# Shifted copies of x split into 112, 15 and 1 rows, a narrower wait for the v products, and a new order table, in an eight-core transformer kernel

## The edit

Three things are changed.

1. `shift_x` makes its main copy in two transfers instead of one: 112 rows and 15 rows (`SPREAD = 112`), then the one row of the tile before as until now. The counts that the readers wait for rise from 32 to 48 (`moves`).
2. The first product of v in a pass waits for the split of the first two pieces of wqkv alone (columns 768 to 1535 in both halves of the rows, which hold all of v) instead of all four. The first product of q or k waits for all four.
3. The table `ORDER` and the banks are new throughout, for all five engines.

The diff without most of the tables:

```diff
+SPREAD = 112
...
     "SP": (
-        "KS RT.0~1 X.0~7 KE WD.0~1 XN.0 WD.2 XN.1 WD.3 XN.2~5 WD.4~5 XN.6 WD.6 XN.7 WD.7~8 KP RT.2 WD.9~11 RT.3 WD.12 KT "
...
+        "RT.0~1 X.0~2 KS X.3~6 KE X.7 WD.0~2 XN.0~1 WD.3 XN.2~3 WD.4~5 XN.4~5 WD.6~7 XN.6 KP XN.7 RT.2 WD.8~10 RT.3 WD.11 "
...
     "PE": (
-        "H.0~1 A1.0.0~2 H.2 A1.1.2 A1.2.2 A1.1.0~1 H.3 A2.0.0~1 A1.3.2 S.0.0~3 A1.2.0~1 H.4 A2.1.0 M.0 A2.1.1 A1.3.0 "
...
+        "H.0~1 A1.0.2 A1.1.2 A1.0.0~1 H.2 A1.2.2 A1.1.0~1 H.3 A1.3.2 A2.0.0~1 S.0.0~3 A1.2.0~1 A2.1.0~1 M.0 H.4 S.1.0~3 "
...
 
         def moves(n):
 
-            return (32 if tile_of(n) else 16) * (pass_of(n) + 1)
+            return (48 if tile_of(n) else 32) * (pass_of(n) + 1)
...
                 def shift_x(t, arrived):
-                    sp.dma_start(x_shift[1:P, t, :], x_tok[0:P - 1, t, P:D]).then_inc(arrived[t], 16)
+
+                    for a, b in ((1, SPREAD + 1), (SPREAD + 1, P)):
+                        sp.dma_start(x_shift[a:b, t, :], x_tok[a - 1:b - 1, t, P:D]).then_inc(arrived[t], 16)
                     if t > 0:
                         sp.dma_start(x_shift[0:1, t, :], x_tok[P - 1:P, t - 1, P:D]).then_inc(arrived[t], 16)
...
                     if stage == "A1":
                         g = at[1]
-                        if fresh(seen, ("qkv", pass_of(n))):
-                            eng.wait_ge(piece_split_sem, piece_split.last(pieces_of(pass_of(n), "qkv")))
+                        if fresh(seen, ("qkv", pass_of(n), g == 2)):
+                            eng.wait_ge(piece_split_sem, piece_split.last(pieces_of(pass_of(n), "qkv")[0:KD if g == 2 else 2 * KD]))
```

More of the change, by code:

```diff
@@ L196 @@
 WORK_BANKS = (
-    "0123401243012430142301424301343102410214031401240132041401324021341301413401320431341204120302410231023102341023"
-    "4102413024103241032410324103240312403214032043203124304130241302413421340210340342013420132401340340120123410242"
-    "0420132014302301420302140241023041024321430243012413214304032140324103241302413024134012340124301243102431423042"
-    "3104231042310423104323014230142304214230130130103103103103142031421034210213402130241302413012434012340123401234"
-    "0124301243012430124012013420413123041204120041204120412041204120412041204120412041204120412041201201201201421402"
-    "3140234102341024132421432041320413412034103204132041302130421301240124013240312430124302143021430214302143021432"
-    "0143201432014321421023143102431032410132402041320431341203412034213421034120431240312403124032140321403214032140"
-    "32140321"
+    "0123401234102103421034210123401231410234102342134201204024302430141143142314230430320213402304210314013402102314"
+    "0213402134201342031402134021341032034120342103021304213042310423104213043014302143021430124132432140310243024130"
+    "1423014230142301420134201204323042132103142031234012340124301243014230142301423014230142301423012430214304201324"
+    "0132401324013240134120340134201420142014201420134204210321403213402143021431024313241324132413241203142031420314"
+    "2031420314203142314023102341304213421342130424013240132401324013240132401324013240132401324013240132413241324401"
+    "3240132401324012431021042312031421034210342410324103204312031432104324103241023410231403214032104321042310432014"
+    "3201320423143210432104321042310432104312023021034213043210421320134203412034102340123423420134012340123410234102"
+    "34102341"
 )
```

## The computation

```python
x = x + 0.5 * ffn(layernorm(x))        # ffn: two of the layers below
x = x + attn(layernorm(x))             # causal, 16 heads, q and k rms-normed, rope
x = x + 0.5 * ffn(layernorm(x))

def _layer(x, wqkv, qs, ksc, wo, lg, lb, w1, b1, w2, b2):
    h = shift_token(x)                 # columns 128..255 are those of the token before
    q, k, v = split(h @ wqkv, 3)       # 8 heads of 64
    q, k = rotary_xpos(l2norm(q) * qs, l2norm(k) * ksc)
    o = local_attention(q, k, v)       # windows of 128, own block and the one before
    x = x + o @ wo
    h = layernorm(shift_token(x)) * lg + lb
    a, g = split(h @ w1 + b1, 2)
    return x + (a * gelu(g)) @ w2 + b2

def shift_token(t):
    t1, t2 = jnp.split(t, 2, axis=-1)
    t2 = jnp.pad(t2, ((0, 0), (1, 0), (0, 0)))[:, :-1]
    return jnp.concatenate([t1, t2], axis=-1)
```

## Baseline

| | before |
|---|---|
| runs, us | 936.78, 947.80, 951.33 |
| median, us | 947.8 |
| the profiled execution, us | 936.77 |
| its slowest core's span, us | 935.0 |
| spans of all cores, us | 927.0 to 935.0 |
| PE busy | 807.8 (86%) |
| VectorE, ScalarE, GpSimd busy | 588.3, 558.9, 481.6 |
| matmuls | 5814 |
| DMA | 29.81 MB, 32 GB/s on average |

### Profiler output for the unedited kernel

One profiled execution on the slowest core, in us unless ns is written; L12 is line 12 of the kernel. 1 busy time (PEld: TensorE's weight loads), 2 busy tenths in 40 slices (PEclk: granted clock), 3 DMA queues, 4 the chain that ended last, 5 costly groups with the idle time before them and its releaser, 6 DMA issues. The chain is left out here.

```text
span 935.0 us, 17824 instructions; the slowest of 8 cores (927.0 to 935.0 us)
## 1 busy us (share of the span) xinstructions
PE 807.8 (86%) x5814; PEld 683.0 (73%) x5814; DVE 588.3 (63%) x1591; ACT 558.9 (60%) x1041; POOL 481.6 (52%) x619
## 2 busy tenths in 40 slices
PE   0476999999989999998879899899869989888987
PEld 0354898998778899997466555565658988667987
DVE  6378787545678794554867777641876544777341
ACT  1263667746688688556266756577646656656552
POOL 5287665337877583699636000034574146764242
PEclk9777999999999999999889999899979999879998
DMA  5332000201002012012000000210120210200000
GB/s 147 97 64 60 12 13 11 61 14 44 18 8 62 14 46 52 5 38 63 1 1 1 1 1 18 63 31 7 31 58 7 64 39 12 62 2 4 8 12 23
DMA packets 45764, 29.81 MB, mean 32 GB/s; under 512 B 26229, under 2 KB 41068, under 8 KB 45676
## 3 DMA queue, kind: packets, MB, share of 16 engines
q1 hardware_dynamic: 45676, 28.68, 11.4%
HBM read 24.54 MB, written 0.66 MB: 27 GB/s over the span
## 5 line engine op out<-in xcount | busy, mean ns | idle before, releaser
L1588 DVE CUSTOM_DVE_ANT_0 work_ps<-work_ps,rough_mask 128x512 f32<-128x512 f32 (+3 forms) x160 | 91.5, 626 | 28.8 <-PE work_ps L1019 28.1
L855 PE MATMUL work_ps<-hnT_hi,w_hi 128*128 128x256 f32 (+1 forms) x336 | 95.8, 286 | 6.8 <-POOL hnT_lo L1741 4.8
L1697 POOL TENSOR_TENSOR by_cos<-by_cos,by_sin 128x512 f32<-128x512 f32 x53 | 67.9, 1282 | 57.5 <-DVE by_sin L1410 57.5
L857 PE MATMUL work_ps<-hnT_hi,w_lo 128*128 128x256 f32 (+1 forms) x336 | 94.2, 282 | 0.0
L856 PE MATMUL work_ps<-hnT_lo,w_hi 128*128 128x256 f32 (+1 forms) x336 | 93.7, 279 | 0.0
L1748 POOL TENSOR_TENSOR actT_lo<-act,actT_hi 128x256 fp32r<-128x256 f32 (+1 forms) x84 | 59.4, 714 | 62.5 <-ACT actT_hi L1248 62.3
L855 PE MATMUL work_ps<-wqkv_hi,hT_hi 128*128 128x512 f32 x160 | 72.2, 451 | 20.1 <-DVE hT_lo L1392 13.1
L1189 ACT ACTIVATE probs<-st_ps 128x512 f32<-128x512 f32 (+1 forms) x108 | 59.1, 557 | 40.1 <-PE st_ps L935 36.3
L1039 PE MATMUL st_ps<-qT,kT 128*128 128x256 f32 x288 | 73.7, 353 | 8.7 <-ACT qT L1318 5.2
L934 PE MATMUL st_ps<-qA,kA 128*128 128x256 f32 (+1 forms) x216 | 80.0, 372 | 0.0
L1706 POOL TENSOR_TENSOR inv<-inv,minus_half 128x16 f32<-128x16 f32 (+1 forms) x27 | 78.8, 2917 | 2.3
(11 more groups left out here) (204 smaller groups left out, 2572.6 us busy)
## 6 DMA issues: line engine op xcount, KB each, us to landing
staged<-in_L_ffn_wqkv SPq DMA_DIRECT2D x15, 384.0 KB
staged<-in_L_ffn_w SPq DMA_DIRECT2D x16, 341.0 KB
rot<-in_rope_local SPq DMA_DIRECT2D x27, 128.0 KB, 2.3
x_shift<-x_tok SPq DMA_DIRECT2D x53, 63.5 KB
staged<-in_L_ffn_wo SPq DMA_DIRECT2D x8, 256.0 KB
staged<-in_L_ffn_w SPq DMA_DIRECT2D x4, 384.0 KB
res<-in_L_attn_x SPq DMA_DIRECT2D x8, 128.0 KB, 5.7
staged<-in_L_ffn_w SPq DMA_DIRECT2D x4, 256.0 KB
```

The lines of the kernel that those rows point to most:

```text
L855: eng.matmul(to, ahi, bhi, start=(k == 0), stop=False)
L857: last = eng.matmul(to, alo, bhi, start=False, stop=(k == len(parts) - 1))
L1588: eng.tensor_tensor_reduce(keys, keys, mask, 1.0, MASKED, ALU.add, ALU.max, to).then_inc(work.freed(use), 1)
L1697: eng.tensor_tensor(by_cos[:, g, :], by_cos[:, g, :], by_sin[:, g, :], ALU.add).then_inc(rope_sem, 1)
```

## A guess before measuring

TensorE was taken as the bound mid-pass, with time to be had mainly at the start, where it waits. Start 9.3 + copy waits 2.9 + 1.6 - table loads 1 + overlap 2 = 14.8 us off 936.8: 922 us, range 908 to 940.

## Measured

Change in run time: -3.2%.

| | before | changed |
|---|---|---|
| runs, us | 936.78, 944.82, 947.80, 951.33 | 908.75, 908.87, 910.16, 914.41 |
| median, us | 946.3 | 909.5 |
| the profiled execution, us | 936.77 | 910.16 |
| its slowest core's span, us | 935.0 (core 2) | 908.4 (core 4) |
| spans of all cores, us | 927.0 to 935.0 | 900.3 to 908.4 |

The ratio is 0.968 with a 95% interval of 0.959 to 0.977. Measured once more beside the experiments (run changed_again) it was 0.974 (0.972 to 0.976), 911.8 us against 936.2. All kernels here have a second, slower state, in which the cores of one die or both show a lower granted clock; the ratios, and from here on the medians, leave such runs out. The kernel is faster by 2.6 to 3.2%; profile against profile 26.6 us are gone. The forecast was 922 us and a range of 908 to 940.

What follows compares the result with a forecast made beforehand.

Steps and rivals of the forecast that it cites:

- within 2%: Whole kernel: a time between 918 and 955 us, no more than two per cent from before; chance 0.64.
- faster: Whole kernel: a time under 918 us, more than two per cent below before; chance 0.32.
- What bounds the kernel: Mid-pass TensorE is the bound (188.26 of 200 us busy); time can be had at 0 to 100 and 440 to 475 us.
- What one copy costs: Lone shifted copy: 127 rows use one engine at 22 GB/s; split into 112 and 15 rows takes 3.2 us, 1.7 less.
- What SP pays: SP's queue: 53 more issues of about 0.62 us, 33 us; at the start 2.2 us for a tile, later mostly covered.
- The start: First 50 us: earlier load of wo moves q and k squares and qk transposes forward; 9.3 us won, bounds 5.6 to 13.4.
- rival 2: What the start wins by 41 us is lost to the chain that follows: 931 us, chance 0.20.
- The other waits for copies: After 100 us: TensorE's four waits go, 2.9 us at H.21 plus 1.6; VectorE's 15.3 us counted at nothing.
- The order: New stage order: 16 more ScalarE table loads lose 1 us at 0.05 each; more layer overlap wins 2 us.
- (1): Order gives more: half of VectorE's copy waits (7.7) and 6.65 us idle at the attention's start won; 909 us, chance 0.15.
- (4): Copies of 112 and 15 rows take one engine, each copy 0.6 us later: 933 us, chance 0.05.
- (3): ScalarE's added table loads come onto the path, slower than before: 941.5 us with all of them felt, chance 0.10.

## Looking back

### Why the prediction was right or wrong

The range held the time (909.5 and 911.8 in 908 to 940), the forecast of 922 lay 10 to 13 us above it, and "within 2%" had twice the chance of "faster", which came. The largest term of the sum, the start, rests on the wrong wait; that its size came near (9.3 us forecast, 11.2 with the split alone) is luck. Step by step:

- **What bounds the kernel**: right. The middle of a pass gave nothing, the start most.
- **What one copy costs**: the mechanism was right, and the runs with 112 and 113 rows show it. The size was a little off: 3.2 us forecast; at the ten lone copies of the changed kernel whose reader waited it is 3.1 to 5.0 us, 3.6 in the middle, against 4.9 to 5.0 before. Three of them, at 361, 375 and 388 us, take 4.3 to 5.0, and do so with the one row first as well (3.8 to 4.8); why is open.
- **What SP pays**: right in size for one tile, 2.0 us (18.04 to 20.07), forecast 2.2. For the whole start the sign is the opposite: SP issues more transfers and is done sooner, since at the start an issue behind a whole copy took 2.3 us or more and now takes 0.55.
- **The start**: near in its places (first product 19.94, forecast 21; squares 27.15 and 28.54, forecast 28.8 and 31.3; transposes 38.75, forecast about 42) and wrong in its cause and size. The forecast let all 24 matmuls start 0.43 us apart, 10.3 us; from 26.02 us on they start 0.23 apart, and the row takes 8.6. The clock had no term in the sum. The step that failed is "That last wait goes back to ScalarE, which sat 11.49 us until the load of wo landed". Moving that load won nothing, and moving the next gate too, the split of w1 that stood between the two squares, won some 4 us (ratio 0.996). The queue of SP was the bound, over 30 us and eight tiles, and the split shortens it by 10.2 us; TensorE's work is 11.2 us ahead with the split alone. 9.3 was forecast for split and order together. That the next 50 us keep what is won holds with fast copies; with whole ones rival 2 holds: of 10.4 us 2.0 are left at 4% of the work.
- **The other waits for copies**: with the split alone all 4.5 us of TensorE's waits are gone, H.21's among them; in the changed kernel 1.5 us in two places are left. 7.4 us are won behind the start with the split alone, so VectorE's 15.3 us, counted at nothing, may be worth some 3; that isn't shown by itself.
- **The order**: +2 for overlap and -1 for table loads were forecast, 1 us together. With the split, the new order is worth +7; this term was mis-sized. The 0.05 us for a load came from loads that stand between groups; those that the change adds stand inside one. In passes 0 and 1 the 23 switches cost some 2 us together, near that price; whether they cost more elsewhere is open, up to the 8 us that the kernel without gelu gains. The overlap was sought at 440 to 475 us, where TensorE still idles 5.29 us (6.65 before); what shows of the order is 3 to 5 us in passes 2 and 3.
- **The rivals**: (1) named the time, 909, but for other reasons: the waits of VectorE and the idle time at 440 us gave at most some 3 and about 1 us of the 14 it sums. (2) and (4) did not come; a main copy at 22 GB/s, as in (4), is what 113 rows bring back, 941 us. (3) did not come as a slower kernel; its price is at most 8 us. Missing was that split and order depend on each other: apart they give -17 and +8 us, together -24 to -27. The prediction priced the order as if each part stood alone.

### What to carry to other kernels

Before reading a long wait as a stall with one cause, ask which queue feeds it and what stands next in that queue: if the next load lands just as late, the wait only moves. A copy of 127 rows, at 22 GB/s here, should be cut into 112 and 15 rows and not into 113 and 14; one row more or less decides. An order that is made anew for faster transfers must be judged together with them, since it may lose to the old one without them.

### What was not expected of the hardware

- A slow transfer also holds up the queue that issues it: behind a copy of 127 rows at the start the one-row issue takes 2.58 us, behind 112 + 15 rows 0.55 us. With 113 + 14 rows the pair takes 1.8 to 2.8 us to issue at the start, 1.4 with 112 + 15. At the start the kernel paid for this more than for the landing time: the queue is 10.2 us shorter with the split, TensorE's work 11.2 us sooner.
- One row, 112 against 113, moves the whole kernel by 3.1% of its time (0.974 and 1.005).
